# Front of a fused attention and FFN kernel: pairs of tiles for chunk 1, gates of chunk 0 in halves, and a new order up to the first decays

**Profile.** How to read it: one execution, slowest core, us unless ns; L and a number is a source line. 1 busy time by engine, 2 the same in 40 slices (tenths; PEclk the granted TensorE clock), 3 DMA queues, 4 the chain that set the end, 5 groups by cost and what they waited for, 6 DMA issues and landing times.

```text
span 108.4 us, 2360 instructions
## 1 busy us (share of the span) xinstructions
PE 102.9 (95%) x807; PEld 79.0 (73%) x807; DVE 78.9 (73%) x277; ACT 64.5 (60%) x126; POOL 43.2 (40%) x79
## 2 busy tenths in 40 slices
PE   5999999999999999999999999999999999999940
PEld 5966589676868787855486667467689999999930
DVE  2989919999587787649856964796888575656891
ACT  4754688873375797879652361427486657555350
POOL 6666040005050517401999455046046553030570
PEclk9999999999999999999999999999999999999999
DMA  2965440002202000000000000000000000303015
GB/s 56 279 178 182 119 113 19 0 2 46 45 10 45 7 6 0 0 6 0 0 3 0 0 3 6 0 0 0 0 0 0 0 0 6 97 0 97 0 35 161
DMA packets 7659, 4.12 MB, mean 38 GB/s; under 512 B 1888, under 2 KB 7200, under 8 KB 7648
## 3 DMA queue, kind: packets, MB, share of 16 engines
q1 hardware_dynamic: 6896, 3.77, 12.7%
q10 hardware_dynamic: 752, 0.21, 0.8%
HBM read 2.54 MB, written 1.05 MB: 33 GB/s over the span
## 4 chain that ended last, share of the span: by engine, by line
PE 93%; DVE 3%; issue 1%; POOLq 1%; POOL 0%; DVEq 0%
PE banks L608 10%; PE banks L647 10%; PE banks L573 10%; PE banks L581 6%; PE banks L423 5%; PE banks L671 5%; PE banks L480 4%; PE banks L503 4%; PE banks L439 4%; PE banks L412 4%; PE banks L633 3%; PE banks L635 3%; PE banks L531 3%; PE banks L451 3%; PE banks L521 3%; PE banks L403 2%
## 5 line engine op out<-in xcount | busy, mean ns | idle before, releaser
L903 ACT ACTIVATE hid<-banks,b_col,alpha 128x512 f32<-128x512 f32 x16 | 12.2, 776 | 7.6 <-PE banks L635 7.6
L332 POOL TENSOR_SCALAR_AFFINE_SELECT att<-att 128x256 f32<-128x256 f32 x16 | 6.1, 408 | 21.7 <-ACT att L823 21.7
L647 PEld LDWEIGHTS banks<-bin2T,hid 128*128 128x128 f32 x96 | 12.4, 191 | 0.9
L647 PE MATMUL banks<-bin2T,hid 128*128 128x128 f32 x96 | 12.6, 275 | 0.0
L608 PEld LDWEIGHTS banks<-w_down,act_T 128*128 128x128 f32 x64 | 8.2, 191 | 4.1 <-issue 4.0
L384 POOL TENSOR_TENSOR ln_rs<-ln_ve,minus_half 128x1 f32<-128x1 f32 (+1 forms) x7 | 5.3, 754 | 11.9 <-DVE ln_ve L1273 11.8
L868 ACT ACTIVATE gate_s<-banks 128x512 f32<-128x512 f32 x8 | 4.7, 596 | 8.2 <-PE banks L573 8.2
L380 POOL TENSOR_TENSOR k_up<-qk,b_row 128x128 f32<-128x128 f32 x16 | 7.0, 467 | 5.4 <-DVE qk L1245 5.4
L608 PE MATMUL banks<-w_down,act_T 128*128 128x128 f32 x64 | 8.6, 278 | 0.0
L573 PE MATMUL banks<-nT,w_gu 128*128 128x512 f32 x16 | 8.2, 593 | 0.0
L581 PE MATMUL banks<-nT,w_gu 128*128 128x512 f32 x16 | 8.2, 592 | 0.0
(11 more groups left out here) (157 smaller groups left out, 257.0 us busy)
## 6 DMA issues: line engine op xcount, KB each, us to landing
xs<-_attn_hidden_states_dram SPq DMA_DIRECT2D x8, 128.0 KB, 3.1
out_dram<-xh SPq DMA_DIRECT2D x3, 256.0 KB, 2.3
w_in<-in_L_ffn_w_dram SPq DMA_DIRECT2D x2, 256.0 KB, 3.2
k_up<-qk SPq DMA_DIRECT2D x12, 32.0 KB, 2.0
out_dram<-xh SPq DMA_DIRECT2D x3, 64.0 KB, 2.2
gu_in<-in_L_attn_W_gate_dram SPq DMA_DIRECT2D x1, 176.0 KB, 3.3
gu_in<-in_L_attn_W_up_dram SPq DMA_DIRECT2D x1, 176.0 KB, 3.3
w_down<-in_L_attn_W_down_dram SPq DMA_DIRECT2D x2, 64.0 KB, 2.9
```

What stands on the lines that cost most here:

```text
L332: ins = pool.affine_select(out=part, in_=part, compare_op=ALU.is_ge, fill=0.0, base=0, pattern=[[0, TB], [1, P]], channel_multiplier=-1)
L647: ins = pe.matmul(ffn_ps(c, t), hid[:, n % 4, cols(t)], bin2T[:, j, :], start=(j == 0 and t == 0), stop=(j == NF - 1), skip_group_check=True)
L903: act.activation(hid[:, n % 4, :], hid_ps[n % 3], ACT.Gelu, bias=b1_col[:, j:j + 1], scale=alpha1[:, j:j + 1]).then_inc(S["hid_ok"], 1)
```

**Timings so far.**

| | before |
|---|---|
| median of 3 runs | 110.15 us |
| profiled execution, its own time | 110.14 us |
| its span in the profile | 108.4 us |
| TensorE busy | 102.9 us, 95% |
| VectorE busy | 78.9 us, 73% |
| ScalarE busy | 64.5 us, 60% |
| GpSimd busy | 43.2 us, 40% |
| chain that ended last | TensorE 93%, VectorE 3% |

**Reference program.**

```python
h = rms(x, attn_norm_w)
q, k, v = h @ Wq, h @ Wk, h @ Wv                 # 128 -> 64, 64, 128; 4 heads
glog = log_sigmoid(h @ Wgk1 @ Wgk2 + bgk2) / 16  # decay of each key column
o = gla_chunk(q, k, v, glog, 4)                  # causal, decay cumulated over tokens, state carried
o = rms(o, gnorm_w) * silu(h @ Wg)               # gates
x2 = x + o @ Wo
n = rms(x2, mlp_norm_w)
x = layernorm(x + x2 + (silu(n @ W_gate) * (n @ W_up)) @ W_down)
x = layernorm(x + gelu(x @ bin(w1).T + b1) @ bin(w2).T + b2)   # bin(w) = mean|w| of a row * sign(w)
```

**Patch.** Chunk 0's transposes go to two banks, each pair is copied on its own, and its gates are computed in two halves. Chunk 1's tiles are squared, rooted and scaled in two pairs, the second one by ScalarE. The load of the gate weights and that of the value weights have a semaphore each. The second product for the decay logits' weights moves ahead of chunk 0's transposes, and two dummies go. Gates 1, the values of chunks 1 and 3 and the projection of q and k 0 change their places on TensorE; the other engines' orders follow.

```diff
-        def xT_ps(c):
-            return bank(c % 2)
+        def xT_ps(c, t=0):
+            return bank(3 if c == 0 and t >= TB else c % 2)
...
         x_in = [sem(f"x_in{b}") for b in range(NB)]
-        anw_in, attn_w_in, vg_w_in, gk1_w_in, gk2_w_in = sem("anw_in"), sem("attn_w_in"), sem("vg_w_in"), sem("gk1_w_in"), sem("gk2_w_in")
+        anw_in, attn_w_in, gk1_w_in, gk2_w_in = sem("anw_in"), sem("attn_w_in"), sem("gk1_w_in"), sem("gk2_w_in")
+        g_w_in, v_w_in = sem("g_w_in"), sem("v_w_in")
         z_bias_in, wo_w_in, mlp_w_in = sem("z_bias_in"), sem("wo_w_in"), sem("mlp_w_in")
...
-        x_parts = [(0, TB), (TB, TC)] + [(c * TC, (c + 1) * TC) for c in range(1, NC)]
+        x_parts = [(i, i + TB) for i in range(0, 2 * TC, TB)] + [(c * TC, (c + 1) * TC) for c in range(2, NC)]
...
             def turn_x(c):
-                pe.wait_ge(S["xh_dve"], c + (1 if c == 0 else 2))
+                pe.wait_ge(S["xh_dve"], (1, 3, 4, 5)[c])
                 if c >= 2:
-                    pe.wait_ge(S["xT_ok"], c - 1)
+                    pe.wait_ge(S["xT_ok"], c)
                 for t in range(TC):
...
                         pe.wait_ge(S["xh_act"], 1)
-                    ins = pe.transpose(xT_ps(c)[:, cols(t)], xh[:, c * TC + t, :], ident[:, :])
+                    if c == 1 and t == TB:
+                        pe.wait_ge(S["xh_act"], 2)
+                    ins = pe.transpose(xT_ps(c, t)[:, cols(t)], xh[:, c * TC + t, :], ident[:, :])
+                    if c == 0 and t == TB - 1:
+                        ins.then_inc(S["xT_pe"], 1)
                 ins.then_inc(S["xT_pe"], 1)
...
                 if c == 0:
                     pe.wait_ge(S["w_g_ok"], 1)
-                pe.wait_ge(S["xT_ok"], c + 1)
+                    pe.wait_ge(S["xT_ok"], 1)
+                    pe.matmul(g_ps(c)[:, halves(0)], w_g[:, :], xT[:, c, halves(0)], start=True, stop=True)
+                    pe.wait_ge(S["xT_ok"], 2)
+                    pe.matmul(g_ps(c)[:, halves(1)], w_g[:, :], xT[:, c, halves(1)], start=True, stop=True)\
+                        .then_inc(S["g_pe"], 1)
+                    return
+                pe.wait_ge(S["xT_ok"], c + 2)
                 if c >= 2:
...
-            def project_vz(c):
+            def project_vz(c, a=0, z=TC):
                 if c == 0:
...
                     pe.wait_ge(S["w_z_ok"], 1)
-                pe.wait_ge(S["xT_ok"], c + 1)
+                pe.wait_ge(S["xT_ok"], c + 2)
                 if c >= 2:
...
                     pe.wait_ge(S["v_ok"], c - 1)
-                for t in range(TC):
+                for t in range(a, z):
                     ins = pe.matmul(vz_ps(c)[:, t // TB, t % TB, :], xT[:, c, cols(t)], w_vz[:, :],
                                     start=True, stop=True)
-                ins.then_inc(S["vz_pe"], 1)
+                if z == TC:
+                    ins.then_inc(S["vz_pe"], 1)
...
                     pe.wait_ge(S["dsum_ok"], 1)
-                    pe.wait_ge(S["xT_ok"], NC)
+                    pe.wait_ge(S["xT_ok"], NC + 1)
                 else:
...
             pe.transpose(bank(6)[0:R, 0:P], gk1_in[:, :], ident[:, :]).then_inc(S["gk1T_ps"], 1)
-            keep_busy(3)
-            turn_x(0)
+            keep_busy(2)
             pe.wait_ge(S["gk1T_ok"], 1)
...
             pe.matmul(bank(6)[:, 0:DK], gk1T[:, :], gk2_in[:, :], start=True, stop=True).then_inc(S["gkw_ps"], 1)
-            keep_busy(1)
+            turn_x(0)
             project_g(0)
...
             project_vz(0)
+            project_g(1)
             turn_x(2)
-            project_g(1)
+            project_vz(1, 0, 1)
             turn_x(3)
...
             project_g(3)
-            project_vz(1)
+            project_vz(1, 1, TC)
             project_vz(2)
-            project_vz(3)
+            project_qk(0)
+            project_vz(3, 0, TB)
             decay(0)
-            project_qk(0)
+            project_vz(3, TB, TC)
             decay(1)
...
             act.dma_start(gk2_in[:, :], Wgk2).then_inc(gk2_w_in, 16)
-            act.dma_start(w_in[:, 2 * DK + DV:2 * DK + 2 * DV], Wg).then_inc(vg_w_in, 16)
-            act.dma_start(w_in[:, 2 * DK:2 * DK + DV], Wv).then_inc(vg_w_in, 16)
+            act.dma_start(w_in[:, 2 * DK + DV:2 * DK + 2 * DV], Wg).then_inc(g_w_in, 16)
+            act.dma_start(w_in[:, 2 * DK:2 * DK + DV], Wv).then_inc(v_w_in, 16)
             act.wait_ge(S["warm_ok"], 1)
...
-            def scale_x():
-                act.wait_ge(S["xrs_ok"], 2)
-                for i in range(TC - 1, TC):
+            def scale_x(part, a, z):
+                act.wait_ge(S["xrs_ok"], part + 1)
+                for i in range(a, z):
                     ins = act.activation(xh[:, i, :], xs[:, i, :], ACT.Copy, scale=x_rs[:, i:i + 1])
...
+            def copy_xT0(a):
+                act.wait_ge(S["xT_pe"], a + 1)
+                act.activation(xT[:, 0, halves(a)], xT_ps(0, a * TB)[:, halves(a)], ACT.Copy).then_inc(S["xT_ok"], 1)
             def copy_xT(c):
-                act.wait_ge(S["xT_pe"], c + 1)
+                act.wait_ge(S["xT_pe"], c + 2)
                 act.activation(xT[:, c, :], xT_ps(c), ACT.Copy).then_inc(S["xT_ok"], 1)
...
-            scale_x()
             act.wait_ge(anw_in, 16)
-            act.wait_ge(vg_w_in, 32)
+            act.wait_ge(g_w_in, 16)
             act.activation(w_g[:, :], w_in[:, 2 * DK + DV:2 * DK + 2 * DV], ACT.Copy, scale=anw[:, 0:1])\
                 .then_inc(S["w_g_ok"], 1)
-            copy_xT(0)
+            scale_x(1, TC - 1, TC)
+            copy_xT0(0)
+            copy_xT0(1)
+            scale_x(3, TC + TB, 2 * TC)
+            act.wait_ge(v_w_in, 16)
             act.activation(w_vz[:, 0:DV], w_in[:, 2 * DK:2 * DK + DV], ACT.Copy, scale=anw[:, 0:1])\
...
             copy_xT(1)
+            silu_g(1)
             copy_xT(2)
-            silu_g(1)
             copy_xT(3)
...
             decays(0)
+            soft_z(2)
             copy_v(NC - 1)
-            soft_z(2)
             decays(1)
+            copy_k(0)
             soft_z(3)
-            copy_k(0)
             act.wait_ge(S["eps_ok"], 1)
...
                                                    ALU.add, x_ve[:, i:i + 1])
-                if c == 0 or z == TC:
+                if c <= 1 or z == TC:
                     ins.then_inc(S["xve_ok"], 1)
...
-                dve.wait_ge(S["xrs_ok"], 1 + a // TB if c == 0 else c + 2)
+                dve.wait_ge(S["xrs_ok"], 2 * c + 1 + a // TB if c <= 1 else c + 3)
                 for t in range(a, z):
...
                     copy_v(c)
+            def z_negative(c):
                 dve.wait_ge(S["zb_ok"], c + 1)
...
                                   qk_ps(c).rearrange("p (t u) -> p t u", u=P), d3, ALU.mult).then_inc(S["qk_ok"], 1)
-                if c >= 1:
-                    return
+            def shuffle_k(c):
...
             squares_x(1, TB, TC)
-            squares_x(2, 0, TC)
-            scale_x(1, 0, TC)
+            squares_x(2, 0, TB)
+            scale_x(1, 0, TB)
             dve.wait_ge(anw_in, 16)
...
             dve.tensor_scalar(w_vz[:, DV:VZ], bank(6)[:, 0:DK], anw[:, 0:1], None, ALU.mult).then_inc(S["w_z_ok"], 1)
+            squares_x(2, TB, TC)
             squares_x(3, 0, TC)
...
             z_start(0)
+            z_negative(0)
             dve.wait_ge(attn_w_in, 32)
...
             z_start(1)
+            z_negative(1)
             z_end(0)
             z_start(2)
+            z_negative(2)
             z_end(1)
+            scale_qk(0)
             z_start(3)
-            scale_qk(0)
+            shuffle_k(0)
+            z_negative(3)
             z_end(2)
...
```

**Estimate beforehand.** TensorE was taken to bound the kernel, on 93% of the chain that ended last. Gains of 0.55 us (front) and 0.35 us (holes) summed to 0.9: 110.15 - 0.9 = 109.25 us, range 108.6 to 110.0.

**Effect.** Slower: a run takes 0.69% more time than it did.

The changed kernel takes 110.78 us (median of 9 runs, 110.43 to 112.5) against 110.12 us before (9 runs, 110.08 to 110.43). The ratio is 1.0069, 95% interval [1.0037, 1.0101]: slower by about 0.7 us. Three of the nine executions took 111.99 to 112.5 us and six 110.43 to 110.78; the six have a median of 110.57 us. The profiled one is of the three (111.99 us, span 110.2), so its front has to be read apart from the common case.

A forecast was written before the change was run, and what follows sets the result against it.

The forecast's parts named there:

- the front's first part gets faster: Front up to chunk 0's values: gates end near 8.5 us, not 8.93; values start near 8.95, not 9.5; gain about 0.55.
- partly at TensorE's slower level: Chunk 0's gates: half can start at about 7.1 us, running partly at the slower of TensorE's two levels, ending near 8.5.
- The dummy taken as a sign of it: Front before the change: dummy at 7.41 us, 0.42 us for 128 columns against 0.89 for four times 129, showing the slower level.
- chunk 1's transposes, which were to wait no longer: VectorE scales two tiles from about 7.2 us, ScalarE two by about 8.3, so these transposes no longer wait for scalings.
- this lead would stay, carried to the end: From chunk 0's values onward: the front's 0.55 us counts in full in 0.9 us earlier scores, carried to the end.
- qk 0 and half of chunk 3's values around the first decays would close 0.35 us of TensorE's holes: Between chunk 0's values and the scores: the new order closes over half of some 0.6 us of holes, gaining 0.35 us.
- the 0.6 us of holes: TensorE from chunk 0's values to the scores: some 0.6 us idle, including in the second decays and before the scores.
- from the first scores on a shift reaches the end: From the first scores (22.43 us), TensorE's rows follow almost without holes, so a shift should reach the end nearly whole.
- The way to a slower end that was named: Front: ScalarE releases transposes and chunk 1's copy late, TensorE stays slower another microsecond; no gain, about 110.65 us; slower chance 0.07.

**Why the prediction was wrong.**

The forecast was 0.9 us faster: 0.55 us from the front up to chunk 0's values, and 0.35 us from holes of TensorE closed by a new order. The kernel became about 0.7 us slower. The main cause is the new order around the first decays, with half of chunk 3's values behind them. With that order alone put back the kernel took 110.3 us, a ratio of 0.9997 [0.9971, 1.0023] to the kernel before, against 1.0069 [1.0037, 1.0101] for the whole change. With the product for the decay logits' weights moved back behind chunk 0's transposes, the order was still worth 0.4 us (ratio 1.003 with the new order, 0.9994 with the old).

- **That the front's first part gets faster** (chunk 0's gates done near 8.5 us and its values started near 8.95 instead of 9.5) held, in part by luck. In the profiled execution with the order alone put back, whose front is that of the change, the gates were done at 8.23 us and the values started at 8.89. The gates did not run partly at TensorE's slower level. The dummy taken as a sign of it (0.42 us at 7.41) took 0.49 us for its two products in the timeline before, and the 512 columns of the gates behind it 1.10 us. In the profiled execution of the change, at the slower level, 256 columns of the gates alone took 1.19 us, and two transposes 0.64, against 0.41 before. The 0.42 us were the piece of the chain until the gates started. In return chunk 1's transposes, which were to wait no longer, waited until 8.45 us for ScalarE's two scalings (done at 8.39). In the profiled execution of the change the two times were 9.81 and 10.30 us.

TensorE's timeline before the change (start us, length us, line, operation):

```profile
6.64 0.41 PE L403 MATMUL banks<-ident,xh 128*128 128x128 f32 x2
...
7.34 0.49 PE L671 MATMUL banks<-busy 128*128 128x128 f32 x2
7.83 1.10 PE L412 MATMUL banks<-xT,w_g 128*128 128x512 f32 x2
```

And in the profiled execution of the change:

```profile
7.31 0.64 PE L407 MATMUL banks<-ident,xh 128*128 128x128 f32 x2
7.77 1.19 PE L417 MATMUL banks<-xT,w_g 128*128 128x256 f32 x2
```

- **That this lead would stay, carried to the end.** This step failed. From 0.61 us at chunk 0's values it fell to 0.18 by the end of gates 3, those of chunk 3 (14.32 us with the order and the product put back, 14.50 before). Of the 0.43 us lost, 0.33 are the products of one tile of chunk 1's values, which now stand ahead of gates 2 and 3. ScalarE loads its next function table only behind the function of gates 3, at 14.98 us instead of 15.15, and the chain of logs and decays starts from there. So chunk 0's logs lead by 0.17 us (17.17 against 17.34), and the first outputs, the products of chunk 0's masked scores with its values, by 0.18 (25.75 against 25.93). With that tile and gates 1 put back in their places as well, the kernel took 109.97 us, ratio 0.9968 [0.995, 0.9987] against 0.9994 [0.9982, 1.0006] without; its profiled execution shows only 0.10 us of this at the first outputs, so how much of the lead this order holds is not settled. The Trainium skill, on the page "ScalarE: Activation LUTs", section "What ACT_TABLE_LOAD costs", states about 1.28 us for the load, as this trace has it (1.28), and a drain of about 1.38 us beside it; here the load starts 0.02 us behind the function ahead of it and the next function 0.01 us behind the load, so the measurement decides against the drain in this kernel.
- **That qk 0 and half of chunk 3's values around the first decays would close 0.35 us of TensorE's holes.** This step failed too, and in sign. The scores did start 0.13 us earlier than with the old order (22.06 against 22.19 us), but a hole of 0.51 us opened between the scores and the first outputs. VectorE waited 0.42 us for the first exponential, with chunk 3's bias not yet possible, and had that bias and a minimum (the first steps of chunk 3's decay logits) left to do ahead of the masks of the scores and chunk 0's state, on which the outputs wait. They started at 26.14 us instead of 25.75. I had looked at TensorE's holes and not at which of VectorE's work filled its own wait. With ScalarE's functions of chunk 3 alone put back ahead of a copy, the outputs started at 25.97 us, so 0.17 us of the 0.39 came from ScalarE's order. Nor does the trace before show the 0.6 us of holes of which the term was a part: it has TensorE busy in all 12.4 us from 10.0 to 22.4 us, with ends that the profile models, and the rows had only 0.16 us (1.05 us for the second decays, 0.89 for the first). With the new order these took 1.13 and 1.03 us.
- **That from the first scores on a shift reaches the end.** From the first outputs on it nearly does: 0.18 us there is 0.22 at the last chunk's closing products (99.67 against 99.89 us with the order and the product put back). Between scores and outputs it does not. Nor did the 0.22 us come out in the time: the last scaling on VectorE starts that much earlier (105.50 against 105.72 us), yet both spans are 108.4 us, so the last stores, which come behind it, ended no earlier; the ratio to the kernel before is 0.9994.
- **The way to a slower end that was named**, ScalarE releasing transposes and copies late and TensorE staying at its slower level, came to 110.65 us, near the measured time, but by a mechanism that is not the main one, so its nearness is luck. In the profiled execution TensorE's slower level did last longer; what held TensorE first was the 4 KB load for the product that was moved ahead of the transposes (landed at 5.79 us), and nothing of that is needed for the loss in the other executions.

The sum by the rows: 0.18 us won by the front, 0.39 lost at the first outputs, so 0.21 slower; with the product put back behind the transposes the median was 0.28 above before (110.63 against 110.35). What the full change has beyond that is only in part explained. Its three executions near 112 us lift its median; the six others, at 110.57 us, are 0.45 above before. The one near 112 us that was profiled ran all of the front about 1.3 us later than the kernel with the product put back (first outputs at 27.43 against 26.14 us): 0.62 us at the first transposes, the rest at TensorE's slower level. That the wait for that load makes such executions is possible, since the chain of that execution runs through it, and the two kernels without the wait, with the old order and the new, stayed at or below 110.97 us in 16 runs. It is not shown: the kernel with the old order around the decays has the very same front and stayed at or below 111.36 us in 10 runs, the change with a dummy more ahead of the wait at or below 111.16 us in 7, and without the wait the kernel before once took 112.42 us in 24 runs, and the one with ScalarE's functions put back once 114.62.

**What to carry to other kernels.**

Work of the bounding engine that is moved behind a step takes along the work of every engine that feeds on it: look at what filled the other engines' waits, and list their queues up to the next join. A lead in a front is worth what it is at the narrowest later point, here the last gate ahead of a table load, and not what it is where it is won. A wait for a load that is put ahead of the first transposes starts them late in an execution in which the load lands late: here it took 2.5 to 2.8 us in seven profiles and 4.0 in one.

**What was not expected of the hardware.**

The 4 KB load landed 2.6 us after its issue before the change and 4.0 us after it in the profiled execution of the change; the loads of x took 4.0 us in the median there instead of 3.1. The Trainium skill, "DMA: Bandwidth & Descriptors", section "Latency and other measured facts", states that access to HBM takes longer under load and is the largest part of a transfer's fixed cost. The traces show the spread of these loads, and no run here shows its cause.

TensorE idled 0.52 us just ahead of the first transposes in the kernel with the product put back, and kept its faster level (2.4 GHz) all the same: the two transposes behind the idle took 0.44 us, the next two 0.41, the gates' halves 0.70 and 0.59. The rate had risen before the idle, for the six products of the dummies ahead of it took 0.98 us, against 1.49 with the old order put back as well. In the profiled execution of the change, idle 0.32 us, the same four steps took 0.69, 0.64, 1.19 and 1.06 us, the slower level (1.2 GHz), and the rate rose only at about 9.7 us, in the transposes of chunk 1; in all seven other profiles the second pair of transposes, at 6.64 to 6.75 us, took 0.41. The granted clock reads 1.00 in all of these stretches, so the level is read from the durations of equal products. The Trainium skill, "TensorE: Matmul & The Clock Gate", Part 1, says that the point of the rise varies from run to run; these traces agree, and why it came late in one stays open.
